# Gathering projection and residual rows by the permutation, with overlapped attention steps, in an 8-core attention and feed-forward layer

**Profile.** One profiled execution on the slowest core, in us unless ns is written; L12 is line 12 of the kernel. 1 busy time (PEld: TensorE's weight loads), 2 busy tenths in 40 slices (PEclk: granted clock), 3 DMA queues, 4 the chain that ended last, 5 costly groups with the idle time before them and its releaser, 6 DMA issues.

```text
span 1561.1 us, 18519 instructions; the slowest of 8 cores (1531.6 to 1561.1 us)
## 1 busy us (share of the span) xinstructions
PE 1250.7 (80%) x5968; PEld 553.4 (35%) x5968; DVE 881.8 (56%) x1205; ACT 561.8 (36%) x600; POOL 164.3 (11%) x175
## 2 busy tenths in 40 slices
PE   2768999999999999999994332598879899988800
PEld 0223444444444444444442222333323333333300
DVE  5997666766667676665203444213243555576783
ACT  1112333333333333332452111234336676766600
POOL 1000000000000000000000000000300232135363
PEclk9789999999999999999996555698979999999955
DMA  8875777677777767778807900059867993475342
GB/s 261 279 238 182 224 230 233 224 230 230 228 225 228 233 223 233 231 227 214 149 1 110 159 0 1 1 85 287 278 212 192 172 200 119 88 147 151 108 168 102
DMA packets 61935, 277.15 MB, mean 178 GB/s; under 512 B 7104, under 2 KB 7152, under 8 KB 56336
## 3 DMA queue, kind: packets, MB, share of 16 engines
q1 hardware_dynamic: 43264, 201.38, 40.8%
q0 software_dynamic: 18576, 74.59, 22.4%
HBM read 283.28 MB, written 33.55 MB: 203 GB/s over the span
## 4 chain that ended last, share of the span: by engine, by line
PE 70%; DVE 12%; issue 7%; DMA 4%; ACT 4%; POOL 1%; DVEq 1%; ACTq 0%; SPq 0%; POOLq 0%
PE PS L220 41%; PE PS L344 7%; PE PS L244 5%; PE PS L367 5%; PE PS L381 5%; PE PS L299 2%; PE PS L320 2%; ACT AR L682 2%; DVE AR L547 2%; DVE AR L492 1%; DMA y<-AR 1%; DVE AR L484 1%; DVE AR L487 1%; DMA AR<-conv_w 1%; ACT AR L636 1%
## 5 line engine op out<-in xcount | busy, mean ns | idle before, releaser
L220 PE MATMUL PS<-AR 128*128 128x512 bf16 x3072 | 682.7, 386 | 62.5 <-DVE AR L431 57.5
L220 PEld LDWEIGHTS PS<-AR 128*128 128x128 bf16 x3072 | 304.2, 99 | 440.5 <-issue 90.9
L608 ACT ACTIVATE AR<-AR 128x1024 bf16<-128x1024 f32 x192 | 202.9, 1057 | 503.9 <-PE PS L220 491.1
L468 DVE TENSOR_TENSOR AR<-AR 128x512 bf16<-128x512 f32 x192 | 132.9, 692 | 145.2 <-PE PS L220 137.2
L463 DVE TENSOR_TENSOR AR<-AR 128x512 f32<-128x512 f32 x192 | 132.7, 691 | 41.5 <-DVE AR L469 20.3
L682 ACT ACTIVATE AR<-PS 128x1024 bf16<-128x1024 f32 x128 | 124.4, 1022 | 81.3 <-PE PS L367 76.5
L367 PE MATMUL PS<-AR 128*128 128x512 bf16 x512 | 124.2, 382 | 24.4 <-ACT AR L682 18.0
L344 PE MATMUL PS<-AR 128*128 128x512 bf16 x512 | 122.0, 392 | 22.9 <-issue 13.6
L469 DVE TENSOR_TENSOR AR<-AR 128x512 bf16<-128x512 f32 x192 | 131.3, 684 | 0.0
L558 DVE SCALAR_TENSOR_TENSOR AR<-PS,c_projb,AR 128x512 f32<-128x512 f32 x64 | 47.1, 747 | 130.8 <-PE PS L344 86.5
L381 PE MATMUL PS<-AR 128*128 128x512 bf16 x512 | 115.7, 379 | 1.0 <-DVE AR L539 1.0
(11 more groups left out here) (81 smaller groups left out, 928.2 us busy)
## 6 DMA issues: line engine op xcount, KB each, us to landing
AR<-conv_w SPq DMA_DIRECT2D x192, 768.0 KB, 5.9
AR<-ffn POOLq DMA_DIRECT2D x23, 1024.0 KB, 39.6
AR<-xeo SPq DMA_DIRECT2D x16, 1026.0 KB, 9.4
AR<-xT SPq DMA_DIRECT2D x32, 512.0 KB
y<-AR SPq DMA_DIRECT2D x32, 512.0 KB
AR<-proj_w POOLq DMA_DIRECT2D x4, 2048.0 KB, 47.4
AR<-wq POOLq DMA_DIRECT2D x1, 2048.0 KB, 25.3
AR<-wk POOLq DMA_DIRECT2D x1, 2048.0 KB, 20.0
```

The source lines that it names most:

```text
L220: mm = t.matmul(M.bank((c % 2) * 4 + j), M.U[:, i % 2, u, k, :], M.V[:, g * 4 + k, j, :], start=(i % 8 == 0 and k == 0) if c > 1 else (g = ...
L468: v.tensor_add(M.Uf[:, i % 2, 2, :], M.tsum, w[:, 2, :])
L608: s.activation(M.Uf[:, i % 2, 0:2, :], M.wstage[:, i % 3, 0:2, :], AF.Identity).then_inc(S['act_u'], 1)
```

**Old kernel.**

| | before |
|---|---|
| median of 3 runs | 1553.67 us |
| the profiled execution's own time | 1562.63 us |
| its span (core 1, the slowest) | 1561.1 us |
| TensorE matmul busy | 1250.7 us (80%) |
| VectorE, ScalarE, GpSimd busy | 881.8, 561.8, 164.3 us |
| core 1, 860 to 890 us: TensorE busy, granted clock | 9.57 of 30 us, 0.50 |
| core 1, 860 to 890 us: share of the DMA engines, rate | 1.01, 173 GB/s |
| core 1, 1050 to 1100 us: TensorE busy, clock, DMA rate | 41.76 of 50 us, 0.90, 271 GB/s |
| one gather of 128 rows of y by GpSimd (L743, x64) | 1167 ns busy |

**Computes.**

```python
x = L0_attn_inputs                      # (1, 8192, 4096) fp32
x = _layernorm(x + attn(x))
x = _layernorm(x + ffn(x))

# attn: conv over 3 tokens 4096 -> 3*1024, split in q, k, v; blocks of 128 tokens
qh, kh, vh = q @ wq + bq, k @ wk + bk, v @ wv + bv       # 16 heads of 64
scores = jnp.einsum('bqhe,bkhe->bhqk', qh / 8, kh)       # causal in each block
o = jnp.einsum('bhqk,bkhe->bqhe', softmax(scores), vh)
o = jnp.einsum('bqhe,hed->bqd', o, wo) + bo
attn = o @ proj_w + proj_b                               # 1024 -> 4096

# ffn: 16 heads of 256 channels, taken through a permutation
t = x[:, perm].reshape(tokens, 16, 256)
t = gelu(einsum('bhd,hdm->bhm', t, up))                  # 256 -> 1024
t = einsum('bhm,hmd->bhd', t, down).reshape(tokens, 4096)
ffn = t[:, argsort(perm)]
```

**Patch.** The residual and proj_w are laid out in DRAM with features as rows (the projection's bias rides as a 513th column of the residual), and GpSimd gathers rows of both by the permutation. So the projection yields its groups in permuted order: the first half's sums are written by VectorE straight into R, and only the second half's go to y and come back as plain loads issued by SyncE. A gathered block of 128 rows of proj_w has its output features on the partitions; TensorE turns it by eight transposes and ScalarE copies it into the weight buffer, twice per attention step. The attention steps are ordered so that the scores of step it+1 are issued ahead of the transposes of step it, the row maximum and the exponential of step it+1 ahead of what follows of step it, with two buffers for p. The scaling by the reciprocal is one tensor_mul with a broadcast in place of eight instructions, and the copy of the transposes moves pairs of bf16 as int32. Some buffers and the order of the weight loads are changed to make room.

```diff
-WSLOT = (4, 5, 8, 0, 1, 2, 3, 6, 7)
+WSLOT = (8, 0, 1, 2, 3, 6, 7, 4, 5)
...
-        self.mean = f32(AR, 49152, 2, 512)
-        self.rstd = f32(AR, 50176, 2, 512)
-        self.sstat = bf(AR, 51200, 2, 2, 512)
-
-        self.xstage = f32(AR, 45056, 3, 2, 512)
-        self.s1 = f32(AR, 10240, 3, 2, 512)
-        self.s1bf = bf(AR, 13312, 2, 2, 512)
-        self.sqbf = bf(AR, 14336, 2, 2, 512)
+        self.mean = f32(AR, 49168, 2, 512)
+        self.rstd = f32(AR, 50192, 2, 512)
+        self.sstat = bf(AR, 51216, 2, 2, 512)
+
+
+        self.xstage = f32(AR, 45056, 3, 2, 513)
+        self.s1 = f32(AR, 32768, 3, 2, 512)
+        self.s1bf = bf(AR, 48144, 2, 2, 512)
+        self.sqbf = bf(AR, 51216, 2, 2, 512)
...
-        self.p = bf(SC2, 0, 8, 128)
+        self.p = bf(AR, 48144, 2, 8, 128)
+        self.pwstage = bf(AR, 50720, 3, 1024)
...
-        self.xT = ein("xT", [2, 16, 128, 2, 512], F32)
+        self.xT = [ein(f"xT{n}", [D, 513], F32) for n in range(2)]
...
-        self.d_pw = ein("proj_w", [4, 128, 8, 1024], F32)
-        self.d_pb = ein("proj_b", [128, 32], F32)
+        self.d_pw = ein("proj_w", [D, W], F32)
...
-        self.y = [nc.dram_tensor(f"y{n}", [D, 512], F32, kind="Internal")
-                  for n in range(2)]
-        self.y_r = [t.ap().rearrange("(c p) n -> p c n", p=128) for t in self.y]
+        self.y = nc.dram_tensor("y", [H, 128, 2, 512], F32, kind="Internal")
...
-    for it in range(16):
+    def scores(it):
         b, hg, pr = it // 2, it % 2, it % 2
         sc8 = M.scores(pr).rearrange("p (j n) -> p j n", j=8)
-        if it == 0:
-            t.wait_ge(S['act_qkv'], 48)
-            t.wait_ge(S['dve_khz'], 2)
         if it >= 2:
             t.wait_ge(S['act_exp'], it - 1)
         for hl in range(8):
@@ -262,17 +258,36 @@
             mm = t.matmul(sc8[:, hl, :], M.c_ident[:, :], M.c_mask[:, :],
                           start=False, stop=(hl % 4 == 3))
         mm.then_inc(S['pe_sc'], 1)
+
+    t.wait_ge(S['act_qkv'], 48)
+    t.wait_ge(S['dve_khz'], 2)
+    def project(n):
+
+        t.wait_ge(S[f'pwg{n % 3}'], 16 * (n // 3 + 1))
+        if n:
+            t.wait_ge(S['act_pw'], n)
+        for k in range(8):
+            mm = t.transpose(M.pwbank[:, k * 128:(k + 1) * 128],
+                             M.pwstage[:, n % 3, k * 128:(k + 1) * 128], M.c_ident[:, :])
+        mm.then_inc(S['pe_pw'], 1)
+
+    scores(0)
+    for it in range(16):
+        b, hg, pr = it // 2, it % 2, it % 2
+        if it < 15:
+            scores(it + 1)
+        project(2 * it)
         t.wait_ge(S['dve_p'], it + 1)
         if it >= 2:
             t.wait_ge(S['dve_pt'], it - 1)
         for hl in range(8):
             mm = t.transpose(M.ptbank[pr][:, hl * 128:(hl + 1) * 128],
-                             M.p[:, hl, :], M.c_ident[:, :])
+                             M.p[:, pr, hl, :], M.c_ident[:, :])
         mm.then_inc(S['pe_tp'], 1)
         t.wait_ge(S['dve_pt'], it + 1)
-        if it >= 2:
-            t.wait_ge(S['act_o'], it - 1)
-        ob = M.obank(pr)
+        if it >= 1:
+            t.wait_ge(S['act_o'], it)
+        ob = M.obank()
         for hl in range(8):
             h = hg * 8 + hl
             off = (h % 2) * 64
@@ -281,6 +296,7 @@
                           start=True, stop=True,
                           tile_position=(0, 64) if h % 2 else None)
         mm.then_inc(S['pe_o'], 1)
+        project(2 * it + 1)
...
-        if hf == 0 and n % 8 == 0:
-            t.wait_ge(S[f'pw{n // 8}'], 16)
...
+    def row_max(it):
+        v.wait_ge(S['pe_sc'], it + 1)
+        v.reduce_max(M.nmx[:, it % 2:it % 2 + 1], M.scores(it % 2), axis=AX.X,
+                     negate=True).then_inc(S['dve_red'], 1)
+
+    row_max(0)
     for it in range(16):
         pr = it % 2
-        v.wait_ge(S['pe_sc'], it + 1)
-        v.reduce_max(M.nmx[:, pr:pr + 1], M.scores(pr), axis=AX.X,
-                     negate=True).then_inc(S['dve_red'], 1)
         v.wait_ge(S['act_exp'], it + 1)
-        v.reduce_sum(M.ssum8, M.p, axis=AX.X).then_inc(S['dve_soft'], 1)
+        if it:
+            v.wait_ge(S['dve_p'], it)
+        v.reduce_sum(M.ssum8, M.p[:, pr, :, :], axis=AX.X).then_inc(S['dve_soft'], 1)
         v.wait_ge(S['dve_soft'], 2 * it + 1)
         v.reciprocal(M.rec8, M.ssum8).then_inc(S['dve_soft'], 1)
         v.wait_ge(S['dve_soft'], 2 * it + 2)
-        for hl in range(8):
-            op = v.tensor_scalar(M.p[:, hl, :], M.p[:, hl, :],
-                                 M.rec8[:, hl:hl + 1], None, ALU.mult)
-        op.then_inc(S['dve_p'], 1)
+        v.tensor_mul(M.p[:, pr, :, :], M.p[:, pr, :, :],
+                     M.rec8.unsqueeze(2).broadcast_to([128, 8, 128])).then_inc(S['dve_p'], 1)
+        if it < 15:
+            row_max(it + 1)
         v.wait_ge(S['pe_tp'], it + 1)
         if it >= 2:
             v.wait_ge(S['pe_o'], it - 1)
-        v.tensor_copy(M.pT2[:, pr, :], M.ptbank[pr]).then_inc(S['dve_pt'], 1)
+        v.tensor_copy(M.pT2[:, pr, :].bitcast(I32),
+                      M.ptbank[pr].bitcast(I32)).then_inc(S['dve_pt'], 1)
...
-        v.wait_ge(S[f'gat{n % 8}'], 32 * (n // 8 + 1))
+        if n < 16:
+            v.wait_ge(S['dve_s1'], 2 * n + 2)
+        else:
+            v.wait_ge(S[f'yl{n % 8}'], 16 * (n // 8 - 1))
...
-        v.wait_ge(S[f'xs{p % 3}'], 16 * (p // 3 + 1))
-        if j == 0 and p >= 3:
-            v.wait_ge(S[f'yst{p % 3}'], 16 * (p // 3))
-            v.wait_ge(S['act_sq'], p - 2)
-        v.scalar_tensor_tensor(M.s1[:, p % 3, j, :], M.bank(i % 4),
-                               M.c_projb[:, i % 32:i % 32 + 1], M.xstage[:, p % 3, j, :],
+        v.wait_ge(S[f'xs{p % 3}'], 32 * (p // 3 + 1))
+        if p < 16:
+            dst = M.R[:, p, j, :]
+        else:
+            dst = M.s1[:, p % 3, j, :]
+            if j == 0 and p >= 19:
+                v.wait_ge(S[f'yst{p % 3}'], 16 * ((p - 16) // 3))
+                v.wait_ge(S['act_sq'], p - 2)
+        v.scalar_tensor_tensor(dst, M.bank(i % 4), M.xstage[:, p % 3, j, 512:513],
+                               M.xstage[:, p % 3, j, 0:512],
...
-    pf = M.p.rearrange("p a b -> p (a b)")
+    def exp(it):
+        s.wait_ge(S['dve_red'], it + 1)
+        if it >= 2:
+            s.wait_ge(S['pe_tp'], it - 1)
+        s.activation(M.p[:, it % 2, :, :].rearrange("p a b -> p (a b)"), M.scores(it % 2),
+                     AF.Exp, bias=M.nmx[:, it % 2:it % 2 + 1]).then_inc(S['act_exp'], 1)
+
+    def project(n):
+        s.wait_ge(S['pe_pw'], n + 1)
+        s.activation(M.pw[:, n // 8, :, (n % 8) * 128:(n % 8 + 1) * 128],
+                     M.pwbank.rearrange("p (k n) -> p k n", k=8),
+                     AF.Identity).then_inc(S['act_pw'], 1)
+
+    exp(0)
     for it in range(16):
-        b, hg, pr = it // 2, it % 2, it % 2
-        s.wait_ge(S['dve_red'], it + 1)
-        if it >= 1:
-            s.wait_ge(S['pe_tp'], it)
-        s.activation(pf, M.scores(pr), AF.Exp,
-                     bias=M.nmx[:, pr:pr + 1]).then_inc(S['act_exp'], 1)
+        b, hg = it // 2, it % 2
+        if it < 15:
+            exp(it + 1)
+        project(2 * it)
         s.wait_ge(S['pe_o'], it + 1)
         s.activation(M.o[:, hg * 4:(hg + 1) * 4, b * 128:(b + 1) * 128],
-                     M.obank(pr), AF.Identity).then_inc(S['act_o'], 1)
+                     M.obank(), AF.Identity).then_inc(S['act_o'], 1)
+        project(2 * it + 1)
...
-    for n in range(4):
-        g.dma_start(M.pw[:, n, :, :], M.d_pw[n, :, :, :]).then_inc(S[f'pw{n}'], 16)
+    rows = lambda n: bass.IndirectOffsetOnAxis(ap=M.c_perm[:, n:n + 1], axis=0)
+
+    def residual(p):
+        hf = p // 16
+        if p >= 3:
+            g.wait_ge(S['dve_s1'], 2 * (p - 2))
+        for j in range(2):
+            g.indirect_dma_start(M.xstage[:, p % 3, j, :], None, M.xT[hf][:, :],
+                                 rows(2 * (p % 16) + j)).then_inc(S[f'xs{p % 3}'], 16)
+
+    for n in range(32):
+        if n >= 3:
+            g.wait_ge(S['pe_pw'], n - 2)
+        g.indirect_dma_start(M.pwstage[:, n % 3, :], None, M.d_pw[:, :],
+                             rows(n)).then_inc(S[f'pwg{n % 3}'], 16)
+        if n >= 29:
+            residual(n - 29)
 
     def weights(n):
 
         slot, _ = wslot(n)
         g.dma_start(M.Wring[:, slot, :], M.d_ffn[TASKS[n][0], :, :]).then_inc(S[f'wl{slot}'], 16)
-
-    def gather(n):
-        h, hf = TASKS[n]
-        if n >= 8:
-            g.wait_ge(S['dve_yp'], n - 7)
-        if n >= NR:
-            g.wait_ge(S[f'sct{(n - NR) % 8}'], 32 * ((n - NR) // 8 + 1))
-        for j in range(2):
-            g.indirect_dma_start(
-                M.R[:, n % NR, j, :], None, M.y[hf][:, :],
-                bass.IndirectOffsetOnAxis(ap=M.c_perm[:, 2 * h + j:2 * h + j + 1], axis=0)
-            ).then_inc(S[f'gat{n % 8}'], 16)
...
     weights(0)
-    weights(1)
-    weights(2)
+    for p in range(3, 32):
+        residual(p)
+        if p == 30:
+            g.wait_ge(S['pe_pj'], 56)
```

(84 more changed lines are left out.)

**Estimate beforehand.** The prediction took no engine to bound the attention, its sixteen steps being one chain through three engines. Attention -50, projection stall -15 and issue gaps -3 gave -68 us, hence 1486 us, range 1450 to 1525.

**After the run.** The edit saved 3.9% of the run time.

The changed kernel takes 1494.75 us (median of 4 runs, 1489.96 to 1499.46) against 1553.29 us for the kernel before in 4 runs: a ratio of 0.961, with a 95% interval of 0.9544 to 0.9675. The profiled execution took 1497.46 us; its slowest core is core 3 with a span of 1495.9 us.

What follows compares the result with a forecast made beforehand.

Steps and rivals of the forecast that it cites:

- main term: Attention: sixteen serial steps, overlapped, follow each other after 6.3 us instead of 10.57; 68 us off, net -50 us.
- The first wait for gathered weights: Start of attention: TensorE waits for gathered weights queued behind wo, which needs 18.0 us; costs about 18 us.
- The turning of the weights: Attention step: sixteen added transposes, some 2 us at half clock; cycle with eviction about 6.7 us, 5.5 at full clock.
- The rate at which the weights arrive: Attention after the first wait: weights keep up, 1.5 us for each of 32 blocks against 3 us available.
- The projection term: Projection: first-store stall goes, about 15 us felt, and some issue gaps shrink, 3 us in the sum.
- gaps of this kind: Projection: some issue gaps beside the old gathers may shrink; 3 us in the sum.
- The strongest way to the other side: Projection: residual gather round trips make each pair 8 us, adding 95 us, about 1595 us; slower by over 1%: 0.07.
- The feed-forward: Feed-forward part: bound as before, nothing counted except a few us for reloads beside the weights.

**Why the prediction was right, and where its terms were off.**

The prediction said 1486 us, 1450 to 1525, faster by over 1%; the kernel takes 1494.75 us, 58.5 us less than before where 68 us were forecast. Its main term was right for the right reason; how close the smaller terms came is in part luck.

**The main cause is the overlap of the attention steps.** The prediction said that the sixteen steps were one chain through three engines, that overlapped they would follow each other after 6.3 us and not 10.57 us, and that the attention would lose 50 us. Measured, a step takes 5.93 us (mean of eleven on the slowest core), and the stage fell from 171.3 to 120.8 us on the slowest cores, 50.5 of the 65.2 us between their spans. With the overlap alone undone and everything else of the change kept, the attention took 195.3 us in the mean of the cores against 116.5 us, and the kernel took 1562.6 us, no less than before the change. A single scaling instruction instead of eight (1.23 us against 1.40 us in the chain of a step) and the copy as int32 (690 ns against 692 ns) are not where the gain lies. Nor is it the higher granted clock: with the overlap kept and the weights not turned, a step took 5.43 us at a clock of 0.50, the level of the kernel before. That the net came within 1 us of the 50 us forecast is luck in part: the regular steps were shorter than the 6.3 us forecast, and a pause ahead of the last row maximum, 4.8 us on the slowest core, which nobody forecast and whose cause is open, gave most of that back.

**The first wait for gathered weights was sized right, 18 us, and so was its reason.** TensorE waited 18.1 us. With the first three blocks gathered ahead of wo the wait was 3.7 us and the attention 9.7 us shorter in the mean (116.5 to 106.8 us). In the queue that GpSimd fills, the gather was served after the load issued ahead of it. The Trainium skill, DMA: Bandwidth & Descriptors, section Two DMAs through the same engine are not ordered, says that descriptors of one queue of a DMA engine start in order; the trace agrees, with wo landing after 18.6 us and the first block only after it, at 848.7 us.

**The turning of the weights is nearly hidden.** The prediction put the step's cycle on the scores, maximum, exponential, eviction and transposes, 6.7 us at half clock and 5.5 us at full clock. The long steps show just that cycle: 6.37 us from one maximum to the next, at a mean granted clock of 0.75 to 0.77. The short ones take 5.43 or 5.44 us over VectorE and the exponential; in one of them the clock was 1.00 and TensorE was busy 2.97 us instead of 4.05. That is also what a step takes without gather and turning (5.43 us, at a clock of 0.50), so the turning lengthens only some steps, by up to 0.94 us. As a whole it costs 22 us of attention in the mean, most of it the first wait.

**The rate at which the weights arrive was right from a wrong reading.** The prediction took 47.4 us as the time in which all 8 MB of the projection weights landed. It is the median of four loads of 2 MB, which landed 29.3 to 63.7 us after they were issued, behind wo. From wo's landing to the last of them about 48 us passed, so the 1.5 us per block that were worked out from it stand by luck. The gathered blocks kept up: on the slowest core TensorE waited for them once, at the start.

**The projection term came near in sum by luck: 18 us were forecast, 12.3 us measured on the slowest cores and 4.7 us in the mean of the cores (152.4 to 147.7), but it is two larger terms that nearly cancel.** The prediction said that the stall of 21.43 us on the first store of y goes because the first half no longer stores, and that 15 us of it is felt. Two steps fail here:

- The stores alone do not make the stall. In the kernel before, with all stores kept and only feed-forward weights 1 and 2 loaded later, TensorE was busy 28.00 of 28 us at the start of the projection instead of 19.31 us, and the projection fell by 12 us in the mean. The stall needs these two loads of 1 MB, issued at that moment with a third; the change moves them away as well. Whether it would also have gone with the stores left out and the three loads in place was not tried. The size was off too: in that stretch TensorE lost 8.7 us on the slowest core (5.8 to 9.8 us on the eight), not 15 us. Half of those 12 us was given back in the kernel before, as the weights then came late to the feed-forward.
- The new place of those two loads was not priced. The change issues them just ahead of the last pair of residual gathers. The last gather then landed 22.57 us after its issue, and TensorE waited 17.2 us for the last sum. With the two loads behind that gather the projection took 132.0 us instead of 147.7, at the same feed-forward stage, and the kernel took 1476.55 us. So the change took up to 29 us of waits out of the projection (161.0 to 132.0 us on the slowest core of before) and put 16.7 us in (148.7 less 132.0). The forecast of 1486 us lies between this 1476.55 us and the 1494.75 us of the change as it stands.

What took the rest of the waits out of the projection was not isolated. In the kernel before there was a second pause, longer than the first, while GpSimd issued sixteen gathers of y one behind the other (1116 to 1136 us); TensorE, the second figure of this row of core 1, was busy 16.14 of 30 us:

```profile
1120.00:1150.00 30.00, 16.14 (x56) 5.20 (x55) 3.67 (x6) 5.90 (x6) 12.28 (x13) 0.72 0.71 224
```

The change has no such burst; with the two weight loads moved in the kernel before, the pause was still there (11.02 of 20 us busy, 1110 to 1130 us). The prediction allowed 3 us for gaps of this kind.

**The strongest way to the other side did not come.** It said that each residual gather's round trip might hold up the projection to 8 us per pair of groups. TensorE was busy 116.00 of 116 us with those gathers running, and with the two loads behind the last gather the whole projection took 132.0 us, 4.12 us for each of the 32 pairs.

**The feed-forward was counted as unchanged**, apart from a few us for reloads. It is 1.5 us shorter on the slowest cores and 4.2 us in the mean. The cause of that difference was not tried.

**What to carry to other kernels.**

When a stage is a chain over three engines at a low clock, order the next step's head ahead of this step's tail on every engine, and count the new cycle engine by engine; work for idle engines can then ride along, here sixteen transposes and two evictions per step for half a microsecond in the mean, beside the wait for their first data. Price each load by what stands behind it in its queue: a bulk load ahead of a small transfer that the next matmul needs cost about 18 us of waiting for wo here and 17 us for two weight loads, and with the small transfers first most or all of the wait went (3.7 us left behind wo, none at the end of the projection). When a stall ends on a transfer, ask which other transfers were issued just before it, before blaming that transfer; to tell the two apart, take each away alone.

**What the runs showed of the hardware beyond that.**

Transfers that one engine issues hold up those of another. In the kernel before, the chain shows 21.43 us for a store issued by SyncE while three weight loads issued by GpSimd ran at a DMA share of 0.93; with one load the share was still 0.90, but the rate was 252 GB/s instead of 180 GB/s, and TensorE had no gap. The Trainium skill, DMA: Bandwidth & Descriptors, section Issuing engines are not separate DMA queues, says that DMAs of all issuing engines run on the same 16 engines and interleave; the trace agrees, since moving loads of one queue removed a wait on the other.

The added transposes lifted the granted clock. In the attention it was 0.50 before, the lower of its two levels (1.2 GHz); with overlap and turning its mean was 0.80, so it stood at 2.4 GHz for part of the time; with the turning but the steps in series it was 0.60, and with overlap but no turning 0.50. So part of the cost of the transposes came back as a faster TensorE: in a step at 1.00 eight weight transposes took 0.61 us, in one at 0.77 they took 1.01 us.
